# Transformer layer on eight cores: gate and up by seven block products in place of eight, transposes on TensorE and VectorE

**Profile.** How to read it: one execution, slowest core, us unless ns; L and a number is a source line. 1 busy time by engine, 2 the same in 40 slices (tenths; PEclk the granted TensorE clock), 3 DMA queues, 4 the chain that set the end, 5 groups by cost and what they waited for, 6 DMA issues and landing times.

```text
span 4148.3 us, 66510 instructions; the slowest of 8 cores (4131.4 to 4148.3 us)
## 1 busy us (share of the span) xinstructions
PE 4087.7 (99%) x26881; PEld 2298.0 (55%) x26881; DVE 948.7 (23%) x1433; ACT 1396.6 (34%) x1610; POOL 286.3 (7%) x434
## 2 busy tenths in 40 slices
PE   7999999999999999999999999999999999999998
PEld 4666666666666766666644444444444444444443
DVE  0054442232222223220054100022000301022024
ACT  1355555555555555556822100000000100000001
POOL 1100000000000000000043000000000000000000
PEclk9999999999999999999999999999999999999999
DMA  9778776465655655656169655448444654456533
GB/s 153 123 175 173 174 169 128 106 136 115 130 114 123 135 111 113 141 119 114 42 218 250 194 170 198 152 153 242 152 153 152 209 186 152 157 165 215 163 127 123
DMA packets 251041, 635.65 MB, mean 153 GB/s; under 512 B 115184, under 2 KB 137712, under 8 KB 212720
## 3 DMA queue, kind: packets, MB, share of 16 engines
q1 hardware_dynamic: 202496, 426.29, 32.6%
q0 software_dynamic: 45792, 196.10, 25.1%
q10 hardware_dynamic: 2448, 8.91, 0.6%
HBM read 643.83 MB, written 119.54 MB: 184 GB/s over the span
## 4 chain that ended last, share of the span: by engine, by line
PE 94%; SPq 2%; DMA 2%; ACT 1%; issue 0%; DVE 0%; POOL 0%; ACTq 0%; DVEq 0%; POOLq 0%
PE pJ L283 16%; PE pC L339 11%; PE pJ L269 11%; PE pS L320 10%; PE pS L412 7%; PE pS L393 7%; PE pS L389 7%; PE pJ L361 4%; PE pC L389 4%; PE pJ L393 3%; PE pC L393 3%; PE pJ L389 3%; PE pJ L412 3%; PE pC L412 3%; SPq L1118 2%; DMA x<-xc 1%
## 5 line engine op out<-in xcount | busy, mean ns | idle before, releaser
L496 ACT ACTIVATE P<-pS 128x1024 bf16<-128x1024 f32 x1024 | 1024.1, 1026 | 307.5 <-PE pS L320 302.3
L283 PE MATMUL pJ<-x,wq 128*128 128x512 bf16 x3072 | 763.3, 381 | 21.1 <-DMA x<-xc 21.1
L339 PEld LDWEIGHTS pC<-V,P 128*128 128x128 bf16 x8192 | 549.3, 98 | 172.0 <-issue 16.8
L339 PE MATMUL pC<-V,P 128*128 128x129 bf16 x8192 | 633.8, 220 | 6.6 <-DVE ctxg L613 6.1
L320 PE MATMUL pS<-Q,K 128*128 128x512 bf16 x2048 | 608.8, 379 | 1.3 <-ACT P L496 1.1
L269 PE MATMUL pJ<-wq,x 128*128 128x256 bf16 x4096 | 514.8, 273 | 0.0
L283 PEld LDWEIGHTS pJ<-x,wq 128*128 128x128 bf16 x3072 | 301.1, 98 | 378.5 <-issue 29.2
L269 PEld LDWEIGHTS pJ<-wq,x 128*128 128x128 bf16 x4096 | 400.8, 98 | 134.7
L609 DVE RECIPROCAL rcp<-pC 128x4 f32<-128x4 f32 x64 | 11.7, 182 | 1505.8 <-PE pC L339 1505.8
L393 PE MATMUL pS<-h1T,wgu 128*128 128x512 bf16 x1408 | 318.3, 379 | 0.0
L389 PE MATMUL pS<-h1T,wgu 128*128 128x512 bf16 x1408 | 318.2, 379 | 0.0
(11 more groups left out here) (107 smaller groups left out, 2648.6 us busy)
## 6 DMA issues: line engine op xcount, KB each, us to landing
wgu<-wgu_scr SPq DMA_DIRECT2D x176, 1024.0 KB, 5.7
x<-xc POOLq DMA_DIRECT2D x256, 512.0 KB, 9.7
wd<-wdn_scr SPq DMA_DIRECT2D x174, 512.0 KB, 3.9
wgu_scr<-bits SPq DMA_DIRECT2D x44, 1024.0 KB, 4.9
wdn_scr<-bits SPq DMA_DIRECT2D x44, 512.0 KB, 4.7
xr<-xrows SPq DMA_DIRECT2D x16, 1024.0 KB, 6.9
h_scr<-h1f POOLq DMA_DIRECT2D x16, 1024.0 KB, 6.4
res<-h_scr POOLq DMA_DIRECT2D x16, 1024.0 KB, 7.5
```

The source lines that it names most:

```text
L283: mm = t.matmul(out, M.wq[:, pair, part, hc, h * 128:(h + 1) * 128], x[:, hc, :], start=(hc == 0), stop=(hc == HC - 1))
L339: mm = t.matmul(M.pC[:, o:o + 129], M.P[n % 3][:, h * 512 + qt * 128:h * 512 + (qt + 1) * 128], M.V[s % 2][:, 2 * p + h, l, :], start=(p = ...
L496: a.activation(out=M.P[n % 3][:], in_=M.pS[n % 2][:], func=AF.Exp, bias=0.0, scale=NORM).then_inc(S.exp_done, 1)
```

**Starting point.**

| | before |
|---|---|
| time, median of 3 | 4156.54 us |
| profiled execution: span of its slowest core | 4148.3 us |
| spans of the 8 cores in it | 4131.4 to 4148.3 us |
| TensorE busy | 4087.7 us, 99% |
| VectorE busy | 948.7 us, 23% |
| ScalarE busy | 1396.6 us, 34% |
| GpSimd busy | 286.3 us, 7% |
| DMA traffic | 635.65 MB in 251041 packets |

**Reference program.**

```python
# x: 4 x 4096 x 2048; 16 heads of 128; I = 5632; 4-bit weights with group scales
a = softmax(q @ k.T / sqrt(128)) @ v          # per head, q, k, v = x @ Wqkv.T
x = layernorm(x + a @ Wproj.T + bproj)
gate, up = split(x @ w_gu.T)                  # w_gu: [2 * 5632, 2048]
y = (silu(gate) * up) @ w_down.T
x = layernorm(x + y / rms(y))
```

**Change tried.** Gate and up of a group are seen as a product of 2x2 blocks: rows gate and up, the 2048 inputs in two halves, and two blocks of 512 tokens. Seven products of 8 matmuls each (128x512) replace eight, so 64 matmuls for a group over 1024 tokens become 56. The token blocks' sums are formed once for each of the two stretches of 1024 tokens, the weights' sums on VectorE for each group, one group ahead, in two buffers; the products are combined on ScalarE and VectorE. The normed rows are transposed by TensorE in fp16 and half of them stay in SBUF; the context is transposed on VectorE in blocks of 32 and stored in runs of 32 elements. The output rows are finished in the buffers of y. The gate and up weights are loaded twice instead of four times.

```diff
-FCH = 4
-WGU_RING = 4
-WD_RING = 9
+FCH = 2
+HALVES = 4
+WD_RING = 8
+OUT_RING = 4
+X_TILES = 8
...
+PRODUCTS = ("m5", "m2", "m1", "m3", "m4", "m7", "m6")
...
+def pe_turn(t, S, M, tile):
+    if tile == 0:
+        t.wait_ge(S.ident_done, 1)
+        t.wait_ge(S.exp_done, SLOTS * STEPS)
+    if tile >= 2:
+        t.wait_ge(S.h1t_evac, tile - 1)
+    t.wait_ge(S.h1b_done, tile + 1)
+    rows = M.h1b[tile % 2][:].rearrange("t (u p j) -> t u j p", u=4, j=4)
+    out = M.pC16 if tile == TILES - 1 else M.pH[tile % 2]
+    for k in range(HC):
+        mm = t.transpose(out[:, k, :], rows[:, k // 4, k % 4, :], M.ident[:])
+    mm.then_inc(S.turned, 1)
+def pe_product(t, M, out, w, x, start, stop):
+    for k in range(HC // 2):
+        mm = t.matmul(out, w(k // 4, k % 4), x[:, :, k, :], start=start and k == 0,
+                      stop=stop and k == HC // 2 - 1, skip_group_check=True)
+    return mm
...
 def pe_gate_up(t, S, M, ch, op, exact):
-    kc = ch * GU_OPS + op
-    b = PAIR_BANKS[kc % 4]
-    t.wait_ge(S.wgu_in[kc % WGU_RING], 16 * (kc // WGU_RING + 1))
+    g = ch * GU_OPS + op
+    r = op % 2
+    a, b, c, d = (M.bank(4 * r + j) for j in range(4))
+    raw, sums = M.wraw[r], M.wsum[r]
+    def part(rows, half):
+        return lambda u, j: raw[:, j, 2 * half + u, rows * 128:(rows + 1) * 128]
+    def summed(k):
+        return lambda u, j: sums[:, k, 2 * j + u, :]
+    t.wait_ge(S.w_summed, g + 1)
     if op == 0:
-        t.wait_ge(S.h1t_in[ch % 2], 64 * (ch // 2 + 1))
-    if op >= 4:
-        t.wait_ge(S.h_done, kc - 3)
+        t.wait_ge(S.xs_done, ch + 1)
+    if op >= 2:
+        t.wait_ge(S.v_step, v_steps(g - 2, "plus"))
     elif ch >= 1:
-        t.wait_ge(S.y_evac, 16 * (ch - 1) + (12 if op < 2 else 16))
+        t.wait_ge(S.y_evac, 32 * ch - 8 + 4 * op + 2)
     elif op == 0:
-        t.wait_ge(S.exp_done, SLOTS * STEPS)
-    elif op == 2:
+        t.wait_ge(S.h1t_evac, TILES - 1)
+    else:
+        t.wait_ge(S.h1t_evac, TILES)
         t.wait_ge(S.oc_evac, 4 * TILES)
-    elif op == 3:
-        t.wait_ge(S.ctx_evac, SLOTS * QBLOCKS)
+    pe_product(t, M, b, summed(2), M.x_part(1, 1), True, True).then_inc(S.product_done, 1)
+    if op >= 2:
+        t.wait_ge(S.h_lo, g - 1)
+    pe_product(t, M, a, summed(1), M.x_part(0, 0), True, True).then_inc(S.product_done, 1)
+    if op >= 2:
+        t.wait_ge(S.t_step, t_steps(g - 2, "gate"))
+    elif ch >= 1:
+        t.wait_ge(S.y_evac, 32 * ch - 8 + 4 * op + 4)
+    pe_product(t, M, c, summed(0), M.SX[0], True, True).then_inc(S.product_done, 1)
+    t.wait_ge(S.w_done, g + 1)
+    t.wait_ge(S.m5_copied, g + 1)
+    pe_product(t, M, b, part(0, 0), M.x_part(0, 1), False, True).then_inc(S.product_done, 1)
+    t.wait_ge(S.t_step, t_steps(g, "sum"))
+    pe_product(t, M, a, part(1, 1), M.x_part(1, 0), False, True).then_inc(S.product_done, 1)
+    if g == 0:
         if not exact:
             t.wait_ge(S.flag_done, 1)
-    w = M.wgu[kc % WGU_RING]
-    for kt in range(HC):
-        mm = t.matmul(M.bank(b), w[:, kt % 4, kt // 4, 0:128], M.h1T[ch % 2][:, :, kt, :],
-                      start=(kt == 0), stop=(kt == HC - 1))
-    mm.then_inc(S.gate_done, 1)
-    for kt in range(HC):
-        mm = t.matmul(M.bank(b + 1), w[:, kt % 4, kt // 4, 128:256], M.h1T[ch % 2][:, :, kt, :],
-                      start=(kt == 0), stop=(kt == HC - 1))
-    mm.then_inc(S.up_done, 1)
-def pe_down(t, S, M, ch, oc):
+        t.wait_ge(S.ctx_evac, SLOTS * QBLOCKS)
+        pe_turn(t, S, M, TILES - 1)
+    t.wait_ge(S.m1_copied, g + 1)
+    pe_product(t, M, c, part(0, 1), M.SX[2], False, True).then_inc(S.product_done, 1)
+    if op >= 2:
+        t.wait_ge(S.up_done, g - 1)
+    pe_product(t, M, d, part(1, 0), M.SX[1], True, True).then_inc(S.product_done, 1)
...
+def act_h1t_evac(a, S, M, tile):
+    a.wait_ge(S.turned, tile + 1)
+    turned = M.pC16 if tile == TILES - 1 else M.pH[tile % 2]
+    out = M.X[:, tile] if tile < X_TILES else M.h1b[tile % 2][:].rearrange("p (k t) -> p k t", k=HC)
+    a.copy(out=out, in_=turned).then_inc(S.h1t_evac, 1)
+    if tile >= X_TILES:
+        a.wait_ge(S.h1t_evac, tile + 1)
+        a.dma_start(out=M.d_h1t[tile - X_TILES], in_=out).then_inc(S.h1t_stored[tile % 2], 16)
+def act_gate_copies(a, S, M, g):
+    r = g % 2
+    b, c = M.bank(4 * r + 1), M.bank(4 * r + 2)
+    a.wait_ge(S.product_done, products(g, "m5"))
+    if g == 0:
+        a.wait_ge(S.h1_stored[1], 16 * (TILES // OUT_RING))
+    if g >= 2:
+        a.wait_ge(S.silu_lo, g - 1)
+    a.copy(out=M.tu[r][:], in_=b).then_inc(S.m5_copied, 1)
+    a.wait_ge(S.product_done, products(g, "m1"))
+    if g >= 2:
+        a.wait_ge(S.h_hi, g - 1)
+    a.copy(out=M.v1[r][:], in_=c).then_inc(S.m1_copied, 1)
+def act_silu_hi(a, S, M, g):
+    r = g % 2
+    a.wait_ge(S.product_done, products(g, "m3"))
+    if g == 0:
+        a.wait_ge(S.h1_stored[2], 16 * (TILES // OUT_RING))
+    a.activation(out=M.shi[r][:], in_=M.bank(4 * r + 1), func=AF.Silu, bias=0.0,
+                 scale=2.0 ** 14).then_inc(S.silu_hi, 1)
+def act_silu_lo(a, S, M, g):
+    r = g % 2
+    a.wait_ge(S.t_step, t_steps(g, "gate"))
+    if g >= 2:
+        a.wait_ge(S.h_lo, g - 1)
+    a.activation(out=M.slo[r][:], in_=M.tu[r][:], func=AF.Silu, bias=0.0,
+                 scale=2.0 ** 14).then_inc(S.silu_lo, 1)
...
     v.reciprocal(out=M.rcp[:, c], in_=ctx[:, :, :, 128]).then_inc(S.rcp_done, 1)
-    if c >= 2:
-        v.wait_ge(S.ctx_stored[c % 2], 16 * (c // 2))
     v.wait_ge(S.rcp_done, c + 1)
-    v.tensor_tensor(out=M.ctxg[c % 2][:].rearrange("p (b t) d -> p b t d", b=2),
+    if c >= 1:
+        v.wait_ge(S.ctx_turned, c)
+    v.tensor_tensor(out=M.ctxg[:].rearrange("p (b t) d -> p b t d", b=2),
                     in0=ctx[:, :, :, 0:128],
                     in1=M.rcp[:, c].unsqueeze(3).to_broadcast([128, 2, 2, 128]),
                     op=ALU.mult).then_inc(S.ctx_evac, 1)
+    if c >= 2:
+        v.wait_ge(S.ctx_stored[c % 2], 64 * (c // 2))
+    v.wait_ge(S.ctx_evac, c + 1)
+    v.transpose(out=M.ctxt[c % 2][:], in_=M.ctxg[:].rearrange("p q d -> p (q d)")
+                ).then_inc(S.ctx_turned, 1)
...
+def dve_x_sums(v, S, M, ch, exact):
+    if ch == 0:
+        v.wait_ge(S.pv_done, SLOTS * STEPS)
+        if not exact:
+            for j in range(2):
+                v.wait_ge(S.wt_stored[j], weights_stored(DEQ_UNITS - 2 + j))
+    else:
+        v.wait_ge(S.product_done, products(GU_OPS * ch - 1, "m6"))
+        v.wait_ge(S.h1t_in[0], 16 * X_TILES)
+    pieces = [slice(p, p + 1) for p in range(4)] if ch == 0 else [slice(0, 4)]
+    for s in pieces:
+        for tt in range(s.start, s.stop):
+            if ch == 0:
+                v.wait_ge(S.h1t_evac, 4 + tt + 1)
+        x11, x12, x21, x22 = (M.x_part(half, block)[:, s] for half in range(2) for block in range(2))
+        s1, s2, s3 = (M.SX[k][:, s] for k in range(3))
+        v.tensor_tensor(out=s1, in0=x11, in1=x22, op=ALU.add)
+        yield
+        v.tensor_tensor(out=s2, in0=x11, in1=x12, op=ALU.add)
+        yield
+        v.tensor_tensor(out=s3, in0=x21, in1=x22, op=ALU.add)
+        yield
+        v.tensor_tensor(out=x12, in0=x12, in1=x22, op=ALU.subtract)
+        yield
+        mm = v.tensor_tensor(out=x21, in0=x21, in1=x11, op=ALU.subtract)
+        if s.stop == 4:
+            mm.then_inc(S.xs_done, 1)
+        yield
+def dve_w_sums(v, S, M, g):
+    r = g % 2
+    v.wait_ge(S.wraw_in[r], 16 * (g // 2 + 1))
+    if g >= 2:
+        v.wait_ge(S.product_done, products(g - 2, "m6"))
+    sums = M.wsum[r][:].rearrange("p s (j u) o -> p s j u o", j=4)
+    w11, w12, w21, w22 = (M.quarter(M.wraw[r], rows, half) for rows in range(2) for half in range(2))
+    v.tensor_tensor(out=sums[:, 2], in0=w11, in1=w12, op=ALU.add)
+    v.tensor_tensor(out=sums[:, 1], in0=w21, in1=w22, op=ALU.add)
+    v.tensor_tensor(out=sums[:, 0], in0=w11, in1=w22, op=ALU.add).then_inc(S.w_summed, 1)
+    v.tensor_tensor(out=w12, in0=w12, in1=w22, op=ALU.subtract)
+    v.tensor_tensor(out=w21, in0=w21, in1=w11, op=ALU.subtract).then_inc(S.w_done, 1)
+def dve_gate_up(v, S, M, g):
+    ch, op = divmod(g, GU_OPS)
+    r = g % 2
+    a, b, c, d = (M.bank(4 * r + j) for j in range(4))
+    tu, v1 = M.tu[r][:], M.v1[r][:]
+    v.wait_ge(S.product_done, products(g, "m2"))
+    v.wait_ge(S.m5_copied, g + 1)
+    v.tensor_tensor(out=tu, in0=a, in1=tu, op=ALU.add).then_inc(S.t_step, 1)
+    v.wait_ge(S.m1_copied, g + 1)
+    v.wait_ge(S.t_step, t_steps(g, "sum"))
+    v.tensor_tensor(out=v1, in0=v1, in1=tu, op=ALU.subtract).then_inc(S.v_step, 1)
+    v.wait_ge(S.product_done, products(g, "m3"))
+    v.wait_ge(S.silu_hi, g + 1)
+    v.wait_ge(S.v_step, v_steps(g, "less"))
+    v.tensor_tensor(out=v1, in0=b, in1=v1, op=ALU.add).then_inc(S.v_step, 1)
+    if op < GU_OPS - 1:
+        dve_w_sums(v, S, M, g + 1)
+    v.wait_ge(S.product_done, products(g, "m4"))
+    v.tensor_tensor(out=tu, in0=a, in1=tu, op=ALU.subtract).then_inc(S.t_step, 1)
+    v.wait_ge(S.product_done, products(g, "m7"))
```

(313 more changed lines are left out.)

217 lines of the change are left out of this document (81 added, 136 removed).

**Effect.** New time over old: 0.970, so faster.

| | before | after |
|---|---|---|
| undisturbed executions | 4151.5 to 4161.8 us | 4032.0 and 4033.1 us |
| ratio | | 0.970, 95% interval 0.968 to 0.972 |
| span of the slowest core, profiled | 4148.3 us | 4031.4 us |
| median span of the 8 cores | 4134.5 us | 4028.2 us |
| TensorE / VectorE / ScalarE busy | 99 / 23 / 34% | 98 / 42 / 37% |

What follows compares the result with a forecast made beforehand. The prediction took TensorE, 99% busy, to bound the whole program: 4156.5 - 152 (matmuls removed) + 20 (transposes) + 12 (waits) = 4036 us, range 4018 to 4090 us.

Steps and rivals of the forecast that it cites:

- 704 matmuls at 216 ns are worth 152 us: Gate and up: 5632 matmuls of 512 columns become 4928, and TensorE's saved time goes straight into the total, 152 us.
- 256 transposes cost TensorE 20 us: Added on TensorE: 256 transposes of 128x128, judged by context matmuls of 77 ns each; estimate 20 us.
- Added waits where one stage passes into the next, 12 us in all: TensorE stands a few us where gate and up begin for the second half, a little at other seams; 12 us.
- VectorE keeps up, even if its weight sums went at half the rate: Gate and up: VectorE's work per group takes 8.5 to 11.5 us, under TensorE's 12.1 us.
- The forecast's 11.8 us for sums at half rate: Group start to next group's first three sums: 6.9 + 0.6 + 0.7 + 3.6 us at half rate, under 12.1.
- The strongest way to the other side: Gate and up: weight load and in-order ScalarE, VectorE steps loop over 14 us a group; about 4205 us; slower 0.08.
- VectorE's added context transposes run beside an attention bound by TensorE: Attention: VectorE's new transposes of the context run while TensorE sets the pace; no time was added for them.

**Why the prediction was right in sum, and where it missed.**

The kernel takes 4032.5 us in place of about 4156.5, 3% less; 4036 us was forecast. **The main cause is the 704 matmuls of 512 columns that gate and up no longer need.** With the eight block products put back and all else left as changed, the kernel took 4176.8 us, 144 us more, and all of it in the feed-forward stage (1840.1 against 1693.6 us).

- *704 matmuls at 216 ns are worth 152 us* (the step on what is removed). Right. Seven products take 12.08 us a group after the change, the same 215.7 ns a matmul, fp16 rows against bf16 weights as before bf16 against bf16. Of the 152 us, 146.5 arrived; the difference is about what the start of the second stretch of 1024 tokens costs, 6.4 us (below).
- *256 transposes cost TensorE 20 us.* Nearly: 16 take 1.06 us, 17 us in all.
- *Added waits where one stage passes into the next, 12 us in all.* This is the step that failed. At the seams of the feed-forward stage it was about right, 10 us: TensorE waits 2.1 us for the last transposed tile and its next 16 matmuls take 5.14 us in place of 3.45; at the second stretch it waits 3.6 us for the weight sums, and its next 16 matmuls take 6.25 us in place of 3.45. But the output projection lost 26 us more that no term had. The store of the normed rows had moved from GpSimd's queue to ScalarE's, and with it went GpSimd's wait for the norming step, so the bias add of a later tile (4.51 us on GpSimd) now runs beside VectorE's norming step, which takes 5.45 us in place of 1.35. TensorE stands 25.3 us for the evictions behind it. With that one wait put back the stage fell from 264.4 to 238.2 us and the kernel to 4002.1 us. The prediction had checked the load of VectorE only in gate and up, and by durations from the kernel before, in which those two instructions never met.
- *What made up for it* was no term of the sum either. In the profiled execution before the change the slowest core, which is the one timed, was 14 us behind the median core; after it, 3 us. About half of the 14 us arose in the output projection (234.8 us against a median of 226.9; TensorE waited 9.1 us for evictions), and half in the feed-forward stage (1850.4 against 1843.1 us; TensorE stood 7.5 us for gate and up weights, with the DMA engines full, and ran the matmuls behind at a reduced clock). After the change no core's TensorE waits for these weights. The median core gained 106 us, the slowest 117. So the total lies close to the forecast by luck in part: a missed cost and a missed gain cancel. The gap before the change also varies: in twelve executions it was 3.4 to 21.3 us, and the two with the least took 4136.9 and 4138.5 us. With the eight products put back the cores stay even (1.2 to 4.6 us in seven of eight executions), so it is the rest of the change that evens them; whether by half the weight loads or by the DMA transposes that are gone, no run separates.
- *VectorE keeps up, even if its weight sums went at half the rate.* The first part is right: VectorE is busy 8.25 us in 12.08, and the sums went at the full rate. The second isn't borne out. The chain from a group's start over its first four products, ScalarE's silu on the fourth, VectorE's third combining step and three sums to the next group has 1.4 us to spare, where the busy time leaves 3.8 us; with 3.0 us of VectorE work added ahead of the sums a group took 13.64 us and the kernel 4179.6 us. The forecast's 11.8 us for sums at half rate for this chain would have been 8.5 + 3.6 + 0.25 = 12.4 us by the measured pieces, above the 12.08 us of TensorE (an estimate; no run had such sums). Here 8.5 us is the time from the first product to the first sum, and 0.25 us that from the end of the last sum to the matmul that waits for it.
- *The strongest way to the other side, a loop of over 14 us a group made of the weight load and the in-order steps of ScalarE and VectorE,* did not appear. The loads landed in 4.9 us (median), ahead of the sums: on the slowest core VectorE waited for them once, 0.6 us. Its price was also added up a little low, as 88 times 2 us on top of 4036 us is 4212 and not 4205 us.
- *VectorE's added context transposes run beside an attention bound by TensorE.* They did: TensorE's wait for the attention's evictions went from 6.1 to 6.7 us. The attention still became 3 us longer, 1 to 2 us in the other kernels with the new transposes; TensorE waits 26.7 us for its inputs in place of 21.1 (profiled slowest cores), and their loads land in 12.5 us (median) in place of 9.7, beside context stores in 64-byte runs. No run was made to show the cause.

**What to carry to other kernels.**

Where TensorE has no idle time, count matmuls: a block scheme that took an eighth of them away gave almost exactly that eighth here (146.5 of 152 us), as long as the chain of sums ahead of the next group fits, and it is the chain that has to be added up, not the busy share. When a wait is dropped because its instruction moved to another queue, ask which two instructions it had kept apart; one wait put back was worth 30 us here. And look at the spread of the cores, since the slowest one is timed.

**What the runs showed of the hardware.**

Two VectorE forms made next to no headway beside GpSimd's bias add (`TENSOR_TENSOR` of 128x2048 f32 in SBUF) until the add was over. The norming step, a `TENSOR_SCALAR` of 128x2048 f32, took 5.45 us beside it and 1.35 us alone, and ended 1.08 us after it; an addition of token blocks, a 16-bit `TENSOR_TENSOR` of 128x1024 with both inputs in SBUF, took 3.98 us beside it and 0.67 alone, and ended 0.56 us after it. The add kept its 4.5 us each time. Other forms were not slowed: before the change an eviction with one input in PSUM and one in SBUF (L674) and a statistics step over SBUF (L677) ran wholly beside the add, at 0.69 us each. The Trainium skill, "GPSIMD Engine Reference", section 1 "Specifications", says that GpSimd's SBUF interfaces are shared with VectorE, and that VectorE instructions with two SBUF inputs or in a two-port mode contend. The token sums and the two forms that were not slowed agree with that; that the norming step, with one tensor as input, runs in such a mode is not shown by any row.

After the 3.6 us wait at the second stretch TensorE's granted clock was at its lower level (0.50, where 1.00 is 2.4 GHz) until about 3184 us, and 16 matmuls took 6.25 us from start to start in place of 3.45: the wait cost 2.8 us more than its length. After the 2.1 us wait at the start of the feed-forward stage it was at 0.50 from 2338 to 2341 us. The waits of 1.7 us in the output projection's tiles left that stage's clock at 0.99. The wait and the matmuls at the second stretch:

```profile
3178.74 6.40 PE L445 MATMUL pS<-X,wsum 128*128 128x512 f16 x16 [3.63 <-DVE wsum L883]
3184.99 1.89 PE L445 MATMUL pS<-SX,wsum 128*128 128x512 f16 x8
```

Windows of the changed kernel (window, its us, TensorE busy us (matmuls), clock, DMA share, GB/s):

```profile
3168.00:3175.00 7.00, 7.00 (x33) 1.00 0.47 158
3175.00:3179.00 4.00, 0.37 (x2) 0.82 0.20 82
3179.00:3185.00 6.00, 6.00 (x17) 0.55 0.00 0
3185.00:3191.00 6.00, 6.00 (x29) 1.00 0.02 4
```

Before the change the same showed on the slowest core around its wait for weights, with the DMA engines full:

```profile
2850.00:2870.00 20.00, 15.46 (x61) 0.83 1.04 270
3310.00:3330.00 20.00, 17.03 (x72) 0.91 1.05 327
```
